# Joined GpSimd products, and a B and C product in four row groups, in a Mamba and expert layer

**Profiler page.** How to read it: one execution, slowest core, us unless ns; L and a number is a source line. 1 busy time by engine, 2 the same in 40 slices (tenths; PEclk the granted TensorE clock), 3 DMA queues, 4 the chain that set the end, 5 groups by cost and what they waited for, 6 DMA issues and landing times. The chain is left out here.

```text
span 977.5 us, 13189 instructions
## 1 busy us (share of the span) xinstructions
PE 912.5 (93%) x4204; PEld 601.2 (62%) x4204; DVE 900.1 (92%) x1000; ACT 745.8 (76%) x1356; POOL 893.5 (91%) x425
## 2 busy tenths in 40 slices
PE   6989988999999999999999999999999998677988
PEld 4555455655766566755766567655667557554777
DVE  5889899899999999999999999999999989988983
ACT  4577877888779878888879787888788876567771
POOL 1498899999999999999999999999999999998970
PEclk9998999999999999999999999999999999699999
DMA  5580145011651039111471037310580117401100
GB/s 176 227 295 22 43 164 226 1 68 59 259 202 46 23 114 353 54 68 46 182 293 40 29 102 274 144 68 0 188 331 1 47 60 264 153 22 59 52 1 22
DMA packets 43477, 116.82 MB, mean 120 GB/s; under 512 B 8592, under 2 KB 27024, under 8 KB 34192
## 3 DMA queue, kind: packets, MB, share of 16 engines
q1 hardware_dynamic: 41552, 115.94, 31.9%
q10 hardware_dynamic: 1856, 0.04, 0.1%
HBM read 110.21 MB, written 5.77 MB: 119 GB/s over the span
## 5 line engine op out<-in xcount | busy, mean ns | idle before, releaser
L701 DVE TENSOR_TENSOR_SCAN ring<-ebank,state,ring 128x512 f32<-128x512 f32 (+1 forms) x544 | 626.4, 1203 | 36.8 <-ACT ebank L864 28.7
L553 POOL TENSOR_TENSOR hc<-ring,c_all 128x1024 f32<-128x1024 f32 (+1 forms) x256 | 600.4, 2367 | 18.4 <-DVE ring L701 10.7
L864 ACT ACTIVATE ebank<-dt_,a_neg 128x512 f32<-128x512 f32 (+1 forms) x544 | 353.0, 662 | 143.0 <-DVE ring L701 139.5
L1323 PEld LDWEIGHTS ybank<-ident,hc 128*128 128x128 f32 x1920 | 221.0, 142 | 95.4 <-issue 58.0
L542 POOL TENSOR_TENSOR ring<-b_all,u 128x1024 f32<-128x1024 f32 x110 | 261.1, 2374 | 9.9 <-DVE taken L644 9.5
L1323 PE MATMUL ybank<-ident,hc 128*128 128x128 f32 x1920 | 245.2, 276 | 23.0 <-POOL hc L553 14.3
L681 DVE TENSOR_TENSOR ring<-b_all,ubank 128x1024 f32<-128x1024 f32 x144 | 172.0, 1195 | 0.0
L1248 PE MATMUL gbank<-xT,w 128*128 128x512 f32 x280 | 132.0, 603 | 7.1 <-DVE hb L811 6.8
L1248 PE MATMUL gbank<-xT,w_a 128*128 128x512 f32 x256 | 120.1, 606 | 8.0 <-DVE dt_ L669 4.4
L1248 PE MATMUL gbank<-xs,w_a 128*128 128x512 f32 x224 | 100.8, 593 | 0.7 <-ACT sres L896 0.7
L1248 PEld LDWEIGHTS gbank<-xT,w 128*128 128x128 f32 x280 | 50.2, 192 | 64.0 <-issue 46.0
(11 more groups left out here) (164 smaller groups left out, 854.9 us busy)
## 6 DMA issues: line engine op xcount, KB each, us to landing
b_all<-bc_kept SPq DMA_DIRECT2D x32, 1024.0 KB, 6.7
c_all<-bc_kept SPq DMA_DIRECT2D x32, 1024.0 KB, 8.4
w<-in_L_ffn_w_dram SPq DMA_DIRECT2D x16, 640.0 KB, 4.9
w_a<-in_L_attn_W_in_dram SPq DMA_DIRECT2D x7, 1024.0 KB, 4.8
w_a<-wc_kept SPq DMA_DIRECT2D x7, 1024.0 KB, 4.9
w2s<-in_L_ffn_w_dram SPq DMA_DIRECT2D x8, 640.0 KB, 9.3
xin<-in_L_attn_x_dram SPq DMA_DIRECT2D x9, 512.0 KB, 3.8
x<-in_L_attn_x_dram SPq DMA_DIRECT2D x7, 512.0 KB, 6.4
```

Source lines behind the costliest of these rows:

```text
L553: ch_ok.by(e.tensor_tensor(tile_of(hc, c, q)[:, 0:many, :], tile_of(ring, c, q)[:, 0:many, :], c_all[:, n:n + many, tok], ALU.mult))
L701: h_ok.by(e.tensor_tensor_scan(row, e_of(c, j), row, initial=all_states[:, first:first + 1], op0=ALU.mult, op1=ALU.add))
L864: e_ok.by(e.activation(e_of(c, j), dt_[:, d, tok], ACT.Exp, scale=a_neg[:, d, n0 + n:n0 + n + 1]))
L1323: last = e.matmul(ybank[:, cols(b)], hc[:, q % HC, n, cols(b)], ident[:, :], is_transpose=True, start=(k == 0 and n == 0 and b == 0), stop ...
```

**Old kernel.**

| | us |
|---|---|
| time, median of 3 runs (lowest to highest) | 978.57 (977.22 to 978.98) |
| the profiled execution's own time | 979.27 |
| its span | 977.5 |
| TensorE busy, matmuls | 912.5 (93%) |
| VectorE busy | 900.1 (92%) |
| GpSimd busy | 893.5 (91%) |
| ScalarE busy | 745.8 (76%) |
| scans on VectorE, 544 | 626.4, 1,203 ns each |
| products with C on GpSimd, 256 | 600.4, 2,367 ns each |
| products of B and u on GpSimd, 110 | 261.1, 2,374 ns each |
| u on GpSimd, 31 | 39.9, 1,287 ns each |

**Computes.**

```python
x = x + mamba(layernorm(x))
x = x + ffn(layernorm(x))        # chunk e of 512 tokens: silu(h @ w1[e]) * (h @ w3[e]) @ w2[e]

# mamba: 512 inner channels, 16 states per channel
xs, res = split(rmsnorm(x) @ W_in);  xs = silu(conv(xs))      # 4 taps
dt, B, C = split(xs @ W_x);          dt = softplus(dt @ W_dt)
h_t = exp(A * dt_t) * h_(t-1) + dt_t * B_t * xs_t             # for each channel and state
y_t = sum over states of h_t * C_t
out = x + (y * silu(res)) @ W_out
```

**Modification.** On GpSimd, in the steady chunks, the products of B and u for tiles 10 and 11, 14 and 15, 22 and 23 are each made by one instruction over two tiles, and the set of tiles that GpSimd makes (14, as before) is another. u is made for two blocks of channels by one instruction. VectorE's product for tile 21 stands behind the jobs that follow tile 20. The product for B and C, from the second chunk on, writes 128 tokens to each of four groups of 32 output rows, is read as 128 by 128 elements into the first quarter of the tile yt, and stored from there. ScalarE's residual rows, four at once behind tile 5, come two behind tile 4 and two behind tile 5.

```diff
-    POOL_BU = (1, 4, 7, 10, 11, 14, 17, 18, 21, 22, 23, 24, 27, 29)
+    POOL_BU = (1, 2, 7, 10, 11, 14, 15, 19, 20, 22, 23, 24, 26, 29)
+    TWO = (10, 14, 22)
+    BEHIND = 21
+        bc_b = yt[:, 0:P]
+        BC_AFTER = (1, 0)
+        def steady(c):
+            return 0 < c < E - 1
-                    e.dma_start(bc_kept[:, :], bc_s).then_inc(bc_out.sem, 16)
+                    e.dma_start(bc_kept[:, :].rearrange("m (b t) -> b m t", b=NT), bc_b).then_inc(bc_out.sem, 16)
+            def u_two(d):
+                def job(c, i):
+                    for k in (d, d + 1):
+                        wait_dt(e, c, k)
+                    xs_ok.wait(e, c)
+                    ub_ok.wait(e, c - 1, d + 2)
+                    e.tensor_tensor(u[:, d:d + 2, :], dt_[:, d:d + 2, :], xs[:, d:d + 2, :], ALU.mult).then_inc(u_ok.sem, 2)
+                return job
+            def bu_two(c, q):
+                d, n, many, tok = spot(c, q)
+                u_ok.wait(e, c, d + 1)
+                if d == 0:
+                    b_in[n // SG].wait(e, c)
+                    b_in[(n + NG) // SG].wait(e, c)
+                cb, qb = tile_before(c, q + 1, RING)
+                ch_ok.wait(e, cb, qb + 1)
+                st_ok.wait(e, cb, qb // 2 + 1)
+                dst = ring[:, q % RING:q % RING + 2, :, :].rearrange("p a n t -> p (a n) t")
+                e.tensor_tensor(dst, b_all[:, n:n + 2 * NG, :], u[:, d, :].unsqueeze(1).broadcast_to([P, 2 * NG, TC]), ALU.mult
+                                ).then_inc(bup_ok.sem, 2)
                 r = q + AHEAD
-                if r < Q and r in pool_bu(c):
+                if steady(c) and r in TWO:
+                    bu_two(c, r)
+                elif r < Q and r in pool_bu(c) and not (steady(c) and r - 1 in TWO):
                     bu(c, r)
-            table = [(4, "scan", u_of(ND - 1)), (10, "back", back), (21, "next", front), (24, "front", u_of(0)),
-                     (27, "front", u_of(1)), (29, "front", u_of(2))]
+            table = [(2, "scan", u_two(2)), (10, "back", back), (21, "next", front), (28, "front", u_two(0))]
...
+            def bu_behind(c, i):
+                if steady(c):
+                    bu(c, BEHIND)
...
-                elif q + 1 < Q and q + 1 in dve_bu(c) and (c, q) != (E - 1, QH + 1):
+                elif q + 1 < Q and q + 1 in dve_bu(c) and (c, q) != (E - 1, QH + 1) and not (steady(c) and q + 1 == BEHIND):
                     bu(c, q + 1)
-                     (20, "back", hidden_tail), (21, "back", hidden(2)), ...
+                     (20, "back", hidden_tail), (20, "scan", bu_behind), (21, "back", hidden(2)), ...
             def bc_read(c, i):
-                bc_out.wait(e, c - 1)
                 bank = wait_full(e, i, "BC", 0)
-                read_out(e.activation(bc_s, bank[0:W, :], ACT.Copy), i, "BC", 0)
+                if c == 0:
+                    read_out(e.activation(bc_s, bank[0:W, :], ACT.Copy), i, "BC", 0)
+                else:
+                    wait_full(e, i, "YT", BC_AFTER[i > 0])
+                    read_out(e.activation(bc_b, bank[:, 0:P], ACT.Copy), i, "BC", 0)
             def y_read(d):
...
+                    if has_front(i) and d == BC_AFTER[i > 0] + 1:
+                        bc_out.wait(e, c + 1)
...
-                     ... (5, "back", residual(0, 1)),
+                     ... (4, "back", residual(0)), (5, "front", convolved(2)), (5, "back", residual(1)),
...
-                filled(product(bank[0:W, :], [(wbc[:, k, :], xs[:, k, :]) for k in range(ND)]), i, "BC", 0)
+                for k in range(ND):
+                    for b in range(NT):
+                        last = e.matmul(bank[b * W:(b + 1) * W, 0:P], wbc[:, k, :], xs[:, k, cols(b)], start=(k == 0), stop=(k == ND - 1),
+                                        skip_group_check=True)
+                filled(last, i, "BC", 0)
```

More of the change, by code:

```diff
@@ L569, in _ @@
                     bu(0, q)
-            table = [(4, "scan", u_of(ND - 1)), (10, "back", back), (21, "next", front), (24, "front", u_of(0)),
-                     (27, "front", u_of(1)), (29, "front", u_of(2))]
-            table0 = [(3, "late", u_of(1)), (7, "late", u_of(2)), (10, "late", u_of(3)), (23, "next", front),
-                      (27, "front", u_of(0)), (28, "front", u_of(1)), (29, "front", u_of(2))]
-            run(table, table0, [(4, "scan", u_of(ND - 1))], [], group)
+            table = [(2, "scan", u_two(2)), (10, "back", back), (21, "next", front), (28, "front", u_two(0))]
+            table0 = [(3, "late", u_of(1)), (7, "late", u_of(2)), (10, "late", u_of(3)), (23, "next", front), (28, "front", u_two(0))]
+            run(table, table0, [(2, "scan", u_two(2))], [], group)
         @block.vector
@@ L831, in _ @@
                      (19, "next", x_stats), (19, "scan", gated(1)), (20, "back", hidden(0)), (20, "back", hidden(1)),
-                     (20, "back", hidden_tail), (21, "back", hidden(2)), (22, "back", hidden(3)), (23, "back", hidden(4)),
+                     (20, "back", hidden_tail), (20, "scan", bu_behind), (21, "back", hidden(2)), (22, "back", hidden(3)), (23, "back", hidden(4)),
                      (26, "front", dt_of(1)), (27, "front", dt_of(2)), (30, "scan", gated(2)),
@@ L1213, in _ @@
             table = [(0, "front", before_conv(0)), (1, "front", before_conv(1)), (2, "front", before_conv(2)), (2, "back", y_read(ND - 1)),
-                     (3, "front", before_conv(3)), (3, "front", convolved(0)), (4, "front", convolved(1)), (5, "front", convolved(2)), (5, "back", residual(0, 1)),
+                     (3, "front", before_conv(3)), (3, "front", convolved(0)), (4, "front", convolved(1)), (4, "back", residual(0)), (5, "front", convolved(2)), (5, "back", residual(1)),
                      (7, "front", convolved(3)), (8, "front", silus), (9, "back", rooted2), (9, "back", m_copy),
```

**Effect.** The kernel now needs 2.5% more time.

The changed kernel takes 1002.80 us (median of 4 runs, 1001.09 to 1003.52) against 978.43 us before (the median now of 4 runs): a ratio of 1.0248, with a 95% interval of 1.023 to 1.0266. It is slower by 24.4 us, where 975.8 us was predicted. The profiled execution spans 1001.7 us (977.5 before).

What follows compares the result with a forecast made beforehand. The prediction took GpSimd to set the pace, busy 109.56 of 110 us in a steady chunk. Product joins saving 0.9 us and u joins saving 2.1 us made 3.0 us, for a forecast of 975.8 us, range 973.0 to 980.0.

Steps and rivals of the forecast that it cites:

- off the path: On TensorE, the B and C product, its read and store do not count: 2.3 us to spare, results wanted much later.
- its sum: On GpSimd, savings of 0.9 us from 18 product joins plus 2.1 us from 14 u joins, 3.0 us.
- 0.15 us a join: On GpSimd, every instruction costs 0.15 us whatever its size, so a join saves that; 32 joins, 4.8 us at most.
- a third of the 0.15 us: On GpSimd, joined products of B and u wait for the product just issued, so 18 joins save only 0.9 us.
- VectorE's product for tile 21 into a gap: On VectorE, it fills the 1.53 us wait for ScalarE's exponentials; with split residual rows, about a microsecond of slack a chunk.
- The way to the other side: VectorE runs dry at tiles 10, 14 and 22, 0.5 us at each of 18 pairs: 984.6 us; slower had chance 0.15.

**Why the prediction was wrong.**

**What the time turned on.** The main cause of the 24.4 us is that joining the products of B and u for tiles 14 and 15 on GpSimd holds back the product with C for tile 12, which GpSimd issues next. TensorE, which works its list in order, stands still for that tile for 3.95 us, with the next chunk's first dt product (the matmuls from which dt is made) behind it. Two runs show it. With that one pair made singly again the kernel took 982.28 us; with all pairs kept and only that dt product moved ahead of the waiting transposes of tile 12 it took 980.25 us, against 1002.80 us as changed. So 20.5 and 22.5 of the 24.4 us are this one place, six times over.

**The step that failed.** The prediction took the new product for B and C on TensorE to be off the path because TensorE has 2.3 us to spare in a stretch of 110 us, gave TensorE no term in its sum, and looked for what a late tile does only on VectorE. Spare time of an in-order engine is no slack for what stands behind a wait. One late operand held the dt product, ScalarE waited 2.65 us for it with its exponentials queued behind, VectorE waited 4.86 us in three places, and GpSimd, on whose saving the whole sum rested, waited 1.04 and 3.03 us for VectorE.

**A term that was not in the sum.** Behind its idle stretch TensorE ran at 0.50 of its clock, and the transposes took 1.97 us instead of 1.09 and the dt product 4.38 instead of 3.60. With the gap filled by matmuls whose result is not used, the clock stayed at 1.00 and the kernel took 993.92 us: 8.9 us of the loss are the clock's. The other 13.7 us, down to the 980.25 us with the dt product moved, are the time for which the dt product stood waiting.

**What a join is worth.** The prediction took 0.15 us a join from the rows and summed the joins to a gain of 3.0 us. For u it nearly holds: 2.33 us for the joined one against twice 1.23, a gain of 0.13. For the products of B and u the sum counted a third of the 0.15 us, and it is less than nothing: the join waits 0.23 us for the product with C just issued and costs 4.73 us against twice 2.31, a loss of 0.11. By these figures fourteen joins of u gain 1.8 us, and eighteen of products lose 2.0 us, so the joins together were worth nothing even without the late tile: with the dt product moved ahead a steady chunk took 112.43 us, against 112.53 before. The forecast of 975.8 us is also 0.2 us off its own sum: 978.57 less 3.0 is 975.6.

**The B and C product.** Its new form writes four groups of 32 output rows. It was called off the path, and as a load it is: made three times over, it left the kernel at 1002.10 us. But its shorter time, 1.08 instead of 3.62 us, widens gaps that were there. In the first chunk a wait grows from 0.69 to 3.20 us and the dt product behind it from 3.67 to 5.37 us. With the old form put back the kernel took 1001.02 us, 1.8 us less than as changed, and that dt product took 3.67 us again.

**The rest.** The prediction put VectorE's product for tile 21 into a gap in which VectorE waited for ScalarE, and this came out: the wait there fell from 1.53 to 0.29 us, and with the product back in its ordinary place the kernel took 1006.35 us, 3.5 us more, some of it by the clock, lost at another wait. The way to the other side that the prediction named was that the first tile of a pair comes late and VectorE runs dry, 0.5 us at each of 18 pairs. It had the doubled instruction and the direction right, but not the tile that is late, the one that GpSimd works next, nor the engine that waits: one pair in three cost 3.4 us a chunk (20.5 us in six chunks) by way of TensorE.

**What to carry to other kernels.**

Before two instructions of a saturated engine are joined, look at what that engine issues next and who waits for it: the joined instruction delays that one by the whole second half, 2.3 us here, and an in-order consumer passes the delay on to everything queued behind its wait. Put independent work of the consumer ahead of the wait and not behind it; here moving one product gave back 22.5 us. And work taken off TensorE just ahead of a wait is not neutral, since a longer idle stretch may cost it the clock for what comes next.

**What the runs showed of the hardware.**

Adding 3.6 us of matmuls to TensorE's gap in each steady chunk made the kernel 8.9 us faster. The clock was also lost behind a single gap of 2.72 us (with the old B and C product). Behind two gaps of about 0.9 and 1.6 us with eight transposes between them (with tiles 14 and 15 made singly) it stayed at 1.00 in one chunk and fell to 0.50 in another, so the length of the idle time alone does not tell in these rows whether the clock falls.

The product for B and C in four groups of 32 output rows takes 1.08 us where one group of 32 rows took 3.62 us, for the same products: 3.4 times as fast. The Trainium skill, in "TensorEngine Tiling (Array Packing)", Key Properties, says that such tiles of the array can load weights and multiply in parallel; the 1.08 us agree.
